# Two graph attention layers on eight cores: five scores ahead of the first guard, and other steps for the guard of group 2 and the finish of a group

**Profile.** The page is one execution under the profiler, slowest core; times in us unless marked ns, Lnnn a source line. Parts: engine busy times, 40 slices in busy tenths (PEclk is TensorE's granted clock), DMA queues, the critical chain, the costliest instruction groups (busy, mean ns, idle before and its releaser), DMA issues.

```text
span 368.4 us, 5523 instructions; the slowest of 8 cores (365.4 to 368.4 us)
## 1 busy us (share of the span) xinstructions
PE 312.5 (85%) x1917; PEld 89.5 (24%) x1918; DVE 284.9 (77%) x533; ACT 209.6 (57%) x363; POOL 172.2 (47%) x248
## 2 busy tenths in 40 slices
PE   3231589994999999999999999999999999969790
PEld 2010222221222322322232222223223222212330
DVE  2750698671599799979979989996999799786625
ACT  0020346580667767677767767686778557645530
POOL 8850000020064665867577585747647565830001
PEclk9999959998799999999999999999999999989786
DMA  7999999999991998599499779900000000000000
GB/s 155 180 177 184 204 173 174 171 169 176 171 165 41 148 163 165 97 154 173 77 155 160 131 127 158 168 7 2 0 2 1 0 3 0 2 0 0 3 0 14
DMA packets 5995, 37.28 MB, mean 101 GB/s; under 512 B 720, under 2 KB 1104, under 8 KB 1744
## 3 DMA queue, kind: packets, MB, share of 16 engines
q0 software_dynamic: 4608, 33.56, 55.3%
q1 hardware_dynamic: 1360, 3.38, 3.5%
HBM read 70.35 MB, written 0.13 MB: 191 GB/s over the span
## 4 chain that ended last, share of the span: by engine, by line
PE 40%; DVE 26%; issue 14%; DMA 11%; POOL 5%; ACT 2%; another core or an unknown queue 1%; POOLq 0%; DVEq 0%; ACTq 0%
PE acc L1148 20%; DVE score L809 18%; DMA edges<-in_adj_dram 7%; PE sums L1161 7%; PE score L1130 6%; DMA x<-in_nodes_dram 4%; PE sums L1102 3%; ACT probs L521 1%; PE acc L1121 1%; DVE heights L771 1%; DVE u_wide L786 1%; DVE u_whole L778 1%; PE acc L1181 1%; DVE heights L767 1%
## 5 line engine op out<-in xcount | busy, mean ns | idle before, releaser
L809 DVE SCALAR_TENSOR_TENSOR score<-s_row,nd_col,edges 128x512 f32<-128x512 f32 x288 | 222.4, 817 | 32.7 <-ACT probs L521 31.0
L521 ACT ACTIVATE probs<-score,d_col 128x512 f32<-128x512 f32 x288 | 181.2, 689 | 92.2 <-PE score L1130 92.0
L1148 PE MATMUL acc<-probs,values 128*64 128x512 f32 x576 | 146.8, 632 | 0.0
L1161 PE MATMUL sums<-probs,den_ones 128*9 128x512 f32 x576 | 69.3, 594 | 0.0
L1130 PE MATMUL score<-u_rows,ones_b 32*128 32x512 bf16 x288 | 54.0, 396 | 11.9 <-DVE score L809 10.3
L1148 PEld LDWEIGHTS acc<-probs,values 128*64 128x64 f32 x576 | 36.2, 141 | 61.9 <-issue 48.5
L334 POOL DMA_DIRECT2D edges<-in_adj_dram x32 | 18.0, 571 | 51.7 <-DVE score L809 50.9
L1130 PEld LDWEIGHTS score<-u_rows,ones_b 32*128 32x128 bf16 x288 | 13.2, 91 | 94.9 <-DVE score L809 64.3
L1102 PE MATMUL sums<-edges,guard_weights 128*8 128x512 bf16 x224 | 15.9, 421 | 18.9 <-DMA edges<-in_adj_dram 16.2
L386 POOL TENSOR_TENSOR tmp_a<-value_sum,dens 128x256 f32<-128x256 f32 x7 | 6.9, 990 | 40.8 <-DVE dens L837 26.9
L466 POOL TENSOR_TENSOR stats<-stats,half_neg 128x4 f32<-128x4 f32 x2 | 2.5, 1230 | 38.6 <-DVE stats L948 38.6
(11 more groups left out here) (190 smaller groups left out, 283.2 us busy)
## 6 DMA issues: line engine op xcount, KB each, us to landing
edges<-in_adj_dram POOLq DMA_DIRECT2D x32, 1024.0 KB, 27.1
values<-in_entities_dram SPq DMA_DIRECT2D x1, 1024.0 KB, 8.0
nodes_T_sb<-in_nodes_T_dram SPq DMA_DIRECT2D x8, 128.0 KB, 9.4
x<-in_nodes_dram SPq DMA_DIRECT2D x1, 896.0 KB, 14.2
x<-in_nodes_dram SPq DMA_DIRECT2D x1, 128.0 KB, 18.4
out_dram<-values SPq DMA_DIRECT2D x1, 128.0 KB, 1.7
w_sb<-n_weights_of_layers_dram SPq DMA_DIRECT2D x1, 98.0 KB, 2.4
```

The lines of the kernel that those rows point to most:

```text
L521: nc.scalar.activation(probs[:, k % PROBS, :], score[k % BANKS][:, :], ACT.Exp, bias=d_col[:, layer_of(n), jt:jt + 1], scale=BIG).then_inc ...
L809: dve.scalar_tensor_tensor(out=score[k % BANKS][:, :], in0=s_row[:, n % 2, :], scalar=nd8_col[:, layer_of(n), jt:jt + 1], in1=edges[:, edg ...
L1148: ins = pe.matmul(acc[m % 2][h:h + HALF, :], values[layer_of(n)][:, jt, :], probs[:, k % PROBS, :], start=k < first_step(m) + 2, stop=k >= ...
L1161: last = pe.matmul(sums[q * QUAD:q * QUAD + WINDOWS + 1, :], den_ones[:, :], probs[:, (b * QUADS + q) % PROBS, :], start=b * QUADS == firs ...
```

**Timings so far.**

- measured, median of 3: 369.9 us (369.83 to 370.83)
- profiled execution: 370.2 us, span of the slowest core 368.4 us
- TensorE busy: 312.5 us, 85% of the span
- VectorE / ScalarE / GpSimd busy: 284.9 / 209.6 / 172.2 us
- transfers of edges: 32 of 1 MB each, median 27.1 us from issue to landing
- moved in slices of 9.2 us up to 101 us: 155 to 204 GB/s
- VectorE's idle time ahead of scores until an exponential freed a bank: 31.0 us, 32 times, the longest 8.3 us
- VectorE's idle time until the turned guard sums: 18.6 us, 3 times, the longest 15.1 us

**Computes.**

```python
# layer 0: x (4096 x 64) attends to entity_embs; layer 1: to its own projected rows
scores = (Wh @ a1)[:, None] + (We @ a2)[None, :]
e = jnp.where(scores > 0, scores, 0.2 * scores)
e = jnp.where(adj > 0, e, NEG_BIG)              # adj: 4096 x 4096
attention = jax.nn.softmax(e, axis=1)
h_prime = attention @ values                    # values: entity_embs, then Wh
x = _layernorm(x + elu(h_prime + ...))          # the same twice
```

**Modification.** The first five scores of group 0 stand ahead of the first guard, and the five banks are primed before the guard sums of group 0. Group 1 makes the guard of group 2 from step 16 on in an accumulator bank, as group 0 does for group 1. The guard of group 7's successor and the finish of a group have other steps; the projection of the other queries is cut into nine pieces in place of five.

```diff
-    TURN_AT, KEEP_ATTENDED_AT, KEEP_DEN_AT, TURN_DEN_AT, DEN_AT = 4, 8, 8, 8, 17
-    GUARD_SUMS_AT, KEEP_SUMS_AT, TURN_GUARD_AT = 16, 20, 20
-    GUARD_AT = (17, 24)
-    S_AT, KEEP_S_AT = (16, 24), (20, 28)
-    U_AT, KEEP_U_AT = (24, 28), (27, 31)
+    TURN_AT, KEEP_ATTENDED_AT, KEEP_DEN_AT, TURN_DEN_AT = 4, 8, 8, 8
+    LATE = (0, 1, G - 1)
+    DEN_AT = {G - 1: 14}
+    GUARD_SUMS_AT, KEEP_SUMS_AT, TURN_GUARD_AT = {G - 1: 12}, {G - 1: 16}, {G - 1: 16}
+    GUARD_AT = {0: 24, 1: 24, G - 1: 20}
+    S_AT, KEEP_S_AT = {0: 24, 1: 24, G - 1: 20}, {0: 28, 1: 28, G - 1: 24}
+    U_AT, KEEP_U_AT = {0: 28, 1: 28}, {0: 31, 1: 31, G - 1: 28}
...
-    OWN_ROWS_AT, OWN_AT = 15, 19
-    EXP_NEG_AT = 28
-    WEIGHTS_AT = 16
-    OTHERS_AT = (2, 5, 8, 11, 14, 17)
-    ROWS_AT, LAST_ROWS_AT = (2, 7, 12), (1, 5, 9)
+    OWN_ROWS_AT, OWN_AT = 11, 12
+    EXP_NEG_AT = 25
+    WEIGHTS_AT = 12
+    OTHERS_AT = (5, 7, 9, 11, 13, 15, 17, 19, 21)
+    ATTENDED_ROWS_AT, ROWS_AT = T - 1, (3, 7)
...
-            return acc[m % 2] if m in (1, FIRST, LAST) else sums
+            return acc[m % 2] if m - 1 in LATE or m == LAST else sums
...
-                room = few_products.shape[1]
+                room = few_products.shape[1] // 2
...
+            dve.wait_ge(primed, 1)
+            for k in range(BANKS):
+                score_step(k)
             dve.wait_ge(dve_step, steps[0])
             for _ in guard(0):
                 pass
-            dve.wait_ge(primed, 1)
             for k in range(STEPS):
                 n, jt = divmod(k, T)
-                score_step(k)
+                if k >= BANKS:
+                    score_step(k)
...
-                rows_at = ROWS_AT if n < G else LAST_ROWS_AT
-                if n >= 2 and jt in rows_at:
-                    sum_rows(n - 2, rows_at.index(jt))
+                if n >= 2 and jt in ROWS_AT:
+                    sum_rows(n - 2, 1 + ROWS_AT.index(jt))
+                if 0 < n < G and jt == ATTENDED_ROWS_AT:
+                    sum_rows(n - 1, 0)
...
                 if 0 < n < G and jt == TURN_AT:
                     turn(n - 1)
-                    if n < G - 1:
+                    if n not in LATE:
                         guard_sums(n + 1)
...
-                if n in (0, G - 1) and jt == GUARD_SUMS_AT:
+                if n in LATE and jt == due(GUARD_SUMS_AT, n, 16):
                     guard_sums(n + 1)
...
-            pe.matmul(sums[:, :], ones_b[:, :], u_rows[:, 1, :], start=True, stop=True)
-            guard_sums(0)
-            turn_sums(guard_copy(0))
-
             for i in range(BANKS):
                 last = pe.matmul(score[i][:, :], ones_b[:, :], u_rows[:, 1, :],
                                  start=True, stop=True)
             last.then_inc(primed, 1)
+            pe.matmul(sums[:, :], ones_b[:, :], u_rows[:, 1, :], start=True, stop=True)
+            guard_sums(0)
+            turn_sums(guard_copy(0))
```

More of the change, by code:

```diff
@@ L269, in guard_copy, with due @@
         def guard_copy(m):
-            return m if m < FIRST else 9 if m == FIRST else 11
+            return m if m < 2 else 3 if m == 2 else m + 1 if m < FIRST else 10 if m == FIRST else 12
         def den_copy(m):
-            return m + 2 if m < G - 1 else (10, 12, 13)[m - G + 1]
+            return 2 if m == 0 else m + 3 if m < G - 1 else (11, 13, 14)[m - G + 1]
         def sums_out(c):
-            return score[0] if c == 13 else acc[(0, 1, 0, 1, 0, 1, 0, 1, 0, 0, 1, 1, 0)[c]]
+            return score[0] if c == 14 else acc[(0, 1, 0, 0, 1, 0, 1, 0, 1, 0, 0, 1, 1, 0)[c]]
         def rows_of(g):
             return 3 * g + (g > OWN_GROUP)
-        def due(pair, n):
-            return pair[n in (0, G - 1)]
+        def due(at, n, otherwise):
+            return at[n] if n in at else otherwise
         def by_tile(rows):
@@ L608, in _ @@
                 if 0 < n < G and jt == KEEP_DEN_AT:
-                    keep_sums(guard=n + 1 if n < G - 1 else None, den=n - 1)
-                if n in (0, G - 1) and jt == KEEP_SUMS_AT:
+                    keep_sums(guard=None if n in LATE else n + 1, den=n - 1)
+                if n in LATE and jt == due(KEEP_SUMS_AT, n, 20):
                     keep_sums(guard=n + 1)
@@ L636, in _ @@
                         exp_parts()
-                if n < G and jt == due(KEEP_S_AT, n):
+                if n < G and jt == due(KEEP_S_AT, n, 20):
                     keep_s(n + 1)
-                if n < G and jt == due(KEEP_U_AT, n):
+                if n < G and jt == due(KEEP_U_AT, n, 27):
                     keep_u(n + 1)
@@ L1049, in _ @@
                     dens_ahead = denominators(n - 1) if 0 < n < G else iter(())
-                rows_at = ROWS_AT if n < G else LAST_ROWS_AT
-                if n >= 2 and jt in rows_at:
-                    sum_rows(n - 2, rows_at.index(jt))
+                if n >= 2 and jt in ROWS_AT:
+                    sum_rows(n - 2, 1 + ROWS_AT.index(jt))
+                if 0 < n < G and jt == ATTENDED_ROWS_AT:
+                    sum_rows(n - 1, 0)
                 if n == OWN_GROUP + 2 and jt == OWN_ROWS_AT:
                     sum_rows(OWN_GROUP, 3)
-                if jt >= DEN_AT:
+                if jt >= due(DEN_AT, n, 17):
                     next(dens_ahead, None)
-                if n < G and jt >= due(GUARD_AT, n):
+                if n < G and jt >= due(GUARD_AT, n, 17):
                     next(guards, None)
-                    if n in (0, G - 1):
+                    if n in LATE:
                         next(guards, None)
@@ L1089, in guard_sums @@
                     pe.wait_ge(sum_kept, 1)
-                elif m >= FIRST:
+                elif m - 1 in LATE or m == LAST:
                     pe.wait_ge(den_read, m - 1)
@@ L1110, in turn_sums @@
                 pe.wait_ge(sums_kept, c + 1)
[L1111 to L1119, removed]
+                for m in range(FIRST + 1):
+                    if c == den_copy(m):
+                        pe.wait_ge(attended_made, m + 1)
+                for m in (2, FIRST, LAST):
+                    if c == guard_copy(m):
+                        pe.wait_ge(den_read, m - 1)
                 for t in range(GT):
@@ L1246, in beside @@
             def beside(n, jt):
-                if n < G and jt == due(U_AT, n):
+                if n < G and jt == due(U_AT, n, 24):
                     spread_u(n + 1)
@@ L1257, in beside @@
                     turn_sums(den_copy(n - 1))
-                if n in (0, G - 1) and jt == GUARD_SUMS_AT:
+                if n in LATE and jt == due(GUARD_SUMS_AT, n, 16):
                     guard_sums(n + 1)
-                if n in (0, G - 1) and jt == TURN_GUARD_AT:
+                if n in LATE and jt == due(TURN_GUARD_AT, n, 20):
                     turn_sums(guard_copy(n + 1))
-                if n < G - 1 and jt == due(S_AT, n):
+                if n < G - 1 and jt == due(S_AT, n, 16):
                     spread_s(n + 1)
-                if n == G - 1 and jt == due(S_AT, n):
+                if n == G - 1 and jt == due(S_AT, n, 16):
                     spread_own_s()
```

**Outcome.** Run time went up by 1.2%.

The changed kernel takes 374.5 us, median of 4 runs (373.66 to 375.8), against 369.9 us before: a ratio of 1.012 (95% interval 1.008 to 1.016), where 361.2 us were forecast. The profiled execution's slowest core spans 371.9 us, against 368.4 us.

What follows compares the result with a forecast made beforehand. From 105 to 315 us TensorE was taken to set the pace. The terms gave 369.9 - 7.3 - 0.5 - 1 = 361.1 us; the forecast was 361.2 us, 8 in 10 between 357.5 and 365.0.

Steps and rivals of the forecast that it cites:

- The late guard of group 2: Group 1, step 4: moving group 2's guard sums twelve steps later removes 5.44 us of edge wait and slow clock, 7.3 us together.
- The five early scores: Group 0: first value products start about 3.5 us earlier, but group 1's guard sums then wait for edges; 0.5 us net gain.
- The earlier finish of a group: Last group, chain through GpSimd's and VectorE's finishes of groups 6 and 7: row sums two steps earlier return about 1 us.
- The strongest way to the other side: Group 1's guard sums wait 4 us at low clock, group 2's late guard opens a boundary gap; 8 us returned, time 371 us.
- the late guard's double pace: Group 2's late guard, with two pieces per step beside the scores, opens a gap at its boundary; no separate size given.

**Why the prediction was wrong.**

The forecast was 361.2 us (its terms add up to 361.1); the changed kernel took 374.5 us. Two of its three terms came out, and the third, a small gain, stood where the runs show a large cost.

- **The late guard of group 2: right in mechanism and size.** The forecast was that the guard sums, twelve steps later, would find their edges landed, and that 5.44 us of wait and the slow clock behind it, 7.3 us together, would go. Done alone in the kernel before, this part took group 1 from 39.15 to 31.86 us, and the kernel from 370.8 to 365.1 us.
- **The five early scores: right that almost nothing stays.** The first value products came 2.8 us earlier (47.84 in place of 50.61 us, on the profiled cores), and the guard sums of group 1 then waited 2.30 us for edges still on their way. Both kernels end these sums at 65.3 to 65.4 us. No run has the early scores alone.
- **The earlier finish of a group: here the prediction failed.** It said "Row sums two steps earlier should return about 1 us", and looked only at the last group. The row sums move in every group from 2 on, from steps 7 and 12 to 3 and 7, and in group 7 the own query row follows at 11 and 12. The prediction gave that no cost: from 105 to 315 us it took TensorE to set the pace. With the sums moved, the chain that ended last runs through GpSimd's transfers, its rows and VectorE's sum at the start of a group, where VectorE stood for 1.5 us. This is the main cause of the slower kernel: with the row sums of groups 2 to 7 and the steps of group 7 put back, and all else as changed, the kernel falls from 1.012 to 0.988 of the kernel before, 9.1 us.
- **One half lies in groups 2 to 6, 5.4 us.** GpSimd issues four transfers of edges (2.26 us) at the head of a group, once the scores of the last group are out, and only then makes the rows that VectorE is to sum; VectorE stood at step 3 for 1.5 us in each of four groups, with the scores behind it. It also waited at step 7, 1.2 us on average in seven groups, but groups with that wait alone lost only 0.05 to 0.2 us. Three groups took 32.9 us in place of 31.4. With the row sums at 7 and 12 again in groups 2 to 6 the kernel ran at 0.998 of the kernel before.
- **The other half lies in group 7, 5.0 us.** Key rows, own query row and the small operations behind them, packed into steps 7 to 12, left TensorE without a score for 1.80 us, and on five of eight cores its clock dropped behind that: 35.0 to 38.3 us by core where 33.6 is normal. With the steps of group 7 put back it took 33.6 us on every core, and the kernel 0.999 of the kernel before. Which of the steps of group 7 matters most was not tried.
- **The strongest way to the other side was a different one.** It named edges of groups 1 and 3 and the late guard's double pace. The edges of group 1 did cost 2.3 us, but only what the early scores had won; the guard sums of group 3 began at 115.56 us with no wait for edges; and with the late guard alone group 1 took 31.86 us, at most some 0.6 us more than groups 2 to 6 of that kernel.
- **What could have been read.** The waits of the kernel before already showed VectorE waiting four times, 2.0 us in all, for the squared rows, in groups 2 to 5, which issue edges: at step 7 there was no slack. A sum four steps earlier, with GpSimd's start tied to the last score, had to wait.
- **The last group, open in part.** The 1 us did not come: from its step 4 to the end the eight cores took 54.1 us on average before and 55.2 us after. TensorE has two pauses there, of 1.5 to 1.6 us and, 6.5 us later, of up to 2.2 us. In the kernel before, the clock fell behind the first on all eight cores, and the stretch to the next turn took 32.2 or 32.4 us. On each core with 34.4 to 34.9 us (three in the changed kernel, five with the row sums and the steps of group 7 put back, one with the late guard alone) the clock held behind the first pause, the second was 2.2 us, and the clock fell there. Over the profiled executions this met 20 of 32 cores of the four kernels with early row sums in the last group, and 1 of 16 of the two with late ones. Where it did not, the early sums gave 0.3 to 0.5 us. With only the steps of group 7 put back the last group began at 311.5 to 313.0 us, as in the kernel before (311.9 to 313.8), and five cores were slow, so the moment at which it begins is not the reason. No run moves the last group's row sums alone.

**What to carry to other kernels.**

Moving a consumer (an operation that needs another engine's result) earlier in an engine's program gains only if its producer is ahead there; look first at how long the consumer already waits at the old place, and what stands ahead of the producer on its own engine (here 2.26 us of issuing transfers, tied to the last score). When a change has a part that is sure (a wait of 5.44 us taken away) and a part that "tidies" many repeated places, price the second for each repetition: 1.5 us in each of three groups, 0.2 to 0.4 in two and 3.1 in one outweighed 7 us in one place. Run the parts alone: the sure part was worth 5.6 us and was hidden in a kernel 4.6 us slower.

**What was not expected of the hardware.**

The same hole of 1.80 us in TensorE's work was followed by the full clock on one core (16 denominator products in 1.90 us) and by a lower one on another (3.60 us) in the same execution, with granted clocks from 284 to 292 us of 1.00, all at 2.4 GHz, and 0.63, for the most part at 1.2 GHz. All eight cores had the hole; the clock fell on five and held on three. So a hole that is equal on all cores makes their lengths differ, here 35.0 against 38.3 us for a group, and the slowest core sets the time.
